# The last head pair of an attention stage, split in parts, and the hand-over to a rotated feed-forward layer

### Which function is being tuned?

```python
def attn(x, w_qkv, w_out):                 # 16 heads of 32, causal, float32
    q, k, v = split(x @ w_qkv)
    attn = softmax(where(causal, (q / sqrt(32)) @ k.T, NEG))
    return (attn @ v).reshape(b, s, 512) @ w_out

def ffn(x, SU_ug, SU_dp, Wscale_ug, Wscale_dp, W_up, W_gate, W_down):
    x = fwht(x * SU_ug) / 64
    up, gate = x @ W_up.T * (Wscale_ug[:2048] * 64), x @ W_gate.T * (Wscale_ug[2048:] * 64)
    x = fwht(silu(gate) * up * SU_dp) / 64
    return x @ W_down.T * (Wscale_dp * 64)

x = layernorm(x + attn(x, w_qkv, w_out))   # x: 4 x 1024 x 512
x = layernorm(x + ffn(x, ...))
```

### What does the change do?

The last pair's output is copied by ScalarE (even head) and VectorE (odd head) at once, and its sums are sent off before its heads. The reciprocals of the last two groups are split into a high and a low float32r part on VectorE before they are sent, and spread by one float32r product over 8 partitions (`select_r`). The residual and the last output product alternate by token tile instead of by half; the first two residuals come first. `mix(0)` moves ahead of the last pair's copy, `mix(1)` behind the layernorm, `high_wug(1)` behind the copies of the transformed input, and `low_wug(0)` ahead of two rotation parts. The q and k stacks of pairs 4 to 7 are loaded by head (12 DMAs for a pair instead of 6), and the loads of the last down weights and of the output weights move from before the loop into it.

```diff
 def load_inverse(kt):
-    sp.wait_ge(inverse_done, kt + 1)
+    sp.wait_ge(inverse_done, kt + 1 if kt < 2 else 3 * (kt - 1) + 2)
...
-    sp.dma_start(sums[kt % 2], sum_cols[kt % 2]).then_inc(inverse_ld[kt % 2], 16)
+    for part in range(2):
+        sp.dma_start(words(sums_parts[kt % 2][part * KT:(part + 1) * KT, :]),
+                     words(inverse_part[kt % 2][part][:, :])).then_inc(inverse_ld[kt % 2], 16)
 # store_o
+    if pair == PAIRED - 1:
+        sp.wait_ge(last_out, 1)
+        for one in range(2):
+            sp.dma_start(sum_cols[1][...], o_out[1][...]).then_inc(last_sums, 16)
 # loads
-    for row in range(3):
-        load_pair(pair + PAIRS, row)
+    for one in range(2):
+        for row in range(3):
+            load_head(2 * (pair + PAIRS) + one, row)
+    if g == 2 * PER_PAIR + 3:
+        sp.wait_ge(bf_done, BUTTERFLY)
+        sp.dma_start(wd_raw[3], io["wd"][3]).then_inc(wd_ld[3], 16)
+    if g == 3 * PER_PAIR + 3:
+        sp.wait_ge(consts_done, 1)
+        sp.dma_start(wo_raw, io["wout"]).then_inc(wo_ld, 16)
 # gpsimd
+low_wug(0)
 for r in rots_at(0):
     low_rot(r)
-low_wug(0)
 low_wug(1)
 # scalar
-pair_out(PAIRED - 1)
+act.wait_ge(pv_done, NT)
+act.wait_ge(o_st[1], 128)
+nc.scalar.copy(o_out[1][0:VW, :], psum[0:VW, ...]).then_inc(o_read, 1)
...
 high_wug(0)
-high_wug(1)
...
     nc.scalar.copy(xt[0][:, k, :], bank(k)).then_inc(xt_hi, 1)
+high_wug(1)
 # vector
 def inverse(kt):
...
     nc.vector.reciprocal(sum_cols[kt % 2], sum_cols[kt % 2]).then_inc(inverse_done, 1)
+    if kt >= 2:
+        nc.vector.tensor_copy(inverse_part[kt % 2][0][:, :], sum_cols[kt % 2]).then_inc(inverse_done, 1)
+        nc.vector.tensor_tensor(inverse_part[kt % 2][1][:, :], sum_cols[kt % 2],
+                                words(inverse_part[kt % 2][0][:, :]), ALU.subtract).then_inc(inverse_done, 1)
...
 row_item(AT[("inverse", 2, 0)])
+dve.wait_ge(pv_done, NT - LAG)
+mix(0)
+dve.wait_ge(pv_done, NT)
+nc.vector.tensor_copy(o_out[1][odd, :], psum[odd, ...]).then_inc(last_out, 1)
 o_low(2)
-residual_low(0)
 inverse(3)
-for t in range(1, TT):
+for t in range(TT):
     residual_low(t)
-dve.wait_ge(pv_done, NT)
-mix(0)
 # normalise the last group in two halves, then its low parts
-mix(1)
 # statistics and rstd of the four token tiles
+mix(1)
 # tensor
-mm = nc.tensor.matmul(out, select[:, :], sums[h % 2], start=True, stop=True)
+if h < 2:
+    mm = nc.tensor.matmul(out, select[0:KT, :], sums[h], start=True, stop=True)
+else:
+    mm = nc.tensor.matmul(out, select_r[:, :], sums_parts[h % 2], start=True, stop=True)
...
-for half in range(2):
-    for t in tiles: (residual of t)
-    pe.wait_ge(o_split, 2 + half)
-    for t in tiles:
-        product(t, KT - 1).then_inc(y_full, 1)
+residual(0)
+residual(1)
+for t in range(TT):
+    if t >= 2:
+        residual(t)
+    if t % 2 == 0:
+        pe.wait_ge(o_split, 2 + t // 2)
+    product(t, KT - 1).then_inc(y_full, 1)
```

More of the change, by code:

```diff
@@ L179, in build @@
         had = [sb(f"hadamard{s}", [P, P], F32R) for s in range(2)]
-        select = sb("select", [KT, P], F32)
+        select = sb("select", [2 * KT, P], F32)
+        select_r = sb("select_f32r", [2 * KT, P], F32R)
+        inverse_part = [[sb(f"inverse_part{part}_{s}", [P, QN * KT // P], F32R) for part in range(2)] for s in range(2)]
         neg = [sb(f"neg_max{s}", [P, 16], F32) for s in range(2)]
@@ L231, in build @@
         wo = [at(f"wo{s}", STACKS + s * 2048, [KT, D], F32R) for s in range(2)]
+        sums_parts = [at(f"sums_parts{s}", XR + 21504 + s * QN, [QN], F32R, 2 * KT) for s in range(2)]
         row_mask = at("row_mask", XR + 22528, [BANK])
@@ L278, in build @@
         qk_ld = [sem(f"qk_ld{s}") for s in range(PAIRS)]
+        head_ld = [[sem(f"{parity}_head_ld{s}") for s in range(PAIRS)] for parity in ("even", "odd")]
         max_ld = [sem(f"max_ld{s}") for s in range(4)]
@@ L285, in build @@
         o_st = [sem(f"o_stored{s}") for s in range(4)]
+        last_out, last_sums = sem("last_odd_head_read"), sem("last_sums_stored")
         inverse_done = sem("inverse_done")
@@ L375, in _, with load_head @@
                     sp.dma_start(dst[:, :], io[name]).then_inc(small_ld, 16)
-                def load_pair(pair, row):
-                    slot, h4 = pair // 2 % 2, 2 * (pair % 2)
-                    heads = slice(2 * pair * DH, 2 * (pair + 1) * DH)
+                def load_head(h, row):
+                    rows = slice(row * DH, (row + 1) * DH)
                     for stacks, dram, part in ((qs, q_dram, (0, 0, 1)[row]), (ks, k_dram, (0, 1, 0)[row])):
-                        sp.dma_start(words(stacks[slot][row * DH:(row + 1) * DH, h4:h4 + 2, :]),
-                                     dram[part, heads, :].rearrange("(h r) n -> r h n", r=DH)
-                                     ).then_inc(qk_ld[pair % PAIRS], 16)
+                        sp.dma_start(words(stacks[h // 4 % 2][rows, h % 4, :]), dram[part, h * DH:(h + 1) * DH, :]
+                                     ).then_inc(head_ld[h % 2][h // 2 % PAIRS], 16)
                 def load_pair_early(pair, row):
@@ L413, in store_o @@
                         sp.wait_ge(inverse_ld[kt % 2], 16 * (kt // 2))
+                    if pair == PAIRED - 1:
+                        sp.wait_ge(last_out, 1)
+                        for one in range(2):
+                            sp.dma_start(sum_cols[1][(row0 + one) * DH:(row0 + one + 1) * DH, :],
+                                         o_out[1][one * ODD_HEAD + DH:one * ODD_HEAD + VW, :]).then_inc(last_sums, 16)
                     for one in range(2):
@@ L416, in store_o @@
                         first = one * ODD_HEAD
-                        sp.dma_start(sum_cols[kt % 2][dst, :],
-                                     o_out[pair % 2][first + DH:first + VW, :]).then_inc(o_st[pair % 4], 16)
+                        if pair < PAIRED - 1:
+                            sp.dma_start(sum_cols[kt % 2][dst, :],
+                                         o_out[pair % 2][first + DH:first + VW, :]).then_inc(o_st[pair % 4], 16)
                         sp.dma_start(o_half[kt % 2][dst, :],
@@ L422, in load_inverse @@
                 def load_inverse(kt):
-                    sp.wait_ge(inverse_done, kt + 1)
+                    sp.wait_ge(inverse_done, kt + 1 if kt < 2 else 3 * (kt - 1) + 2)
                     if kt >= 2:
                         sp.wait_ge(rows_full, AT[("inverse", kt - 2, 0)] + 1)
-                    sp.dma_start(sums[kt % 2], sum_cols[kt % 2]).then_inc(inverse_ld[kt % 2], 16)
+                    if kt < 2:
+                        sp.dma_start(sums[kt % 2], sum_cols[kt % 2]).then_inc(inverse_ld[kt % 2], 16)
+                        return
+                    for part in range(2):
+                        sp.dma_start(words(sums_parts[kt % 2][part * KT:(part + 1) * KT, :]),
+                                     words(inverse_part[kt % 2][part][:, :])).then_inc(inverse_ld[kt % 2], 16)
                 sp.dma_start(wd_raw[2], io["wd"][2]).then_inc(wd_ld[2], 16)
@@ L452, in _ @@
                 staged_wait(sp, q_staged[2:] + k_staged[2:])
[L453 to L456, removed]
                 def load_wug(f):
@@ L645, in _ @@
                         nc.scalar.copy(wo[0][:, k, :], wo_raw[:, k, :]).then_inc(wo_hi, 1)
-                pair_out(PAIRED - 1)
+                act.wait_ge(pv_done, NT)
+                act.wait_ge(o_st[1], 128)
+                nc.scalar.copy(o_out[1][0:VW, :], psum[0:VW, OUT_BANKS[1] * BANK:OUT_BANKS[1] * BANK + QN]).then_inc(o_read, 1)
                 o_high(2)
@@ L668, in _ @@
                 high_wug(0)
-                high_wug(1)
                 act.wait_ge(small_ld, 64)
-                act.wait_ge(scales_done, 4)
+                act.wait_ge(scales_done, 5)
                 for t in range(TT):
@@ L765, in _ @@
                 dve.wait_ge(small_ld, 64)
+                nc.vector.tensor_copy(select_r[:, :], select[:, :]).then_inc(scales_done, 1)
                 nc.vector.tensor_scalar(su_ug[:, :], su_ug[:, :], float(D) ** -0.5, None, ALU.mult).then_inc(scales_done, 1)
                 nc.vector.tensor_tensor(ws[:, 0:FT], ws[:, 0:FT], su_dp[:, :], ALU.mult).then_inc(scales_done, 1)
-                dve.wait_ge(scales_done, 3)
+                dve.wait_ge(scales_done, 4)
                 nc.vector.tensor_scalar(ws[:, 0:FT], ws[:, 0:FT], float(INTER) ** -0.5, None,
@@ L772, in inverse @@
                 def inverse(kt):
-                    for pair in (2 * kt, 2 * kt + 1):
-                        dve.wait_ge(o_st[pair % 4], 64 * (pair // 4 + 1))
-                    nc.vector.reciprocal(sum_cols[kt % 2], sum_cols[kt % 2]).then_inc(inverse_done, 1)
+                    dve.wait_ge(o_st[2 * kt % 4], 64 * (kt // 2 + 1))
+                    if kt < KT - 1:
+                        dve.wait_ge(o_st[(2 * kt + 1) % 4], 64 * (kt // 2 + 1))
+                    else:
+                        dve.wait_ge(last_sums, 32)
```

(61 more changed lines are left out.)

### Where does the old version spend its time?

How to read it: one execution, slowest core, us unless ns; L and a number is a source line. 1 busy time by engine, 2 the same in 40 slices (tenths; PEclk the granted TensorE clock), 3 DMA queues, 4 the chain that set the end, 5 groups by cost and what they waited for, 6 DMA issues and landing times.

```text
span 326.5 us, 4326 instructions; the slowest of 8 cores (322.3 to 326.9 us)
## 1 busy us (share of the span) xinstructions
PE 311.9 (96%) x1581; PEld 230.5 (71%) x1581; DVE 178.1 (55%) x368; ACT 141.1 (43%) x209; POOL 177.9 (54%) x89
## 2 busy tenths in 40 slices
PE   4899999999999999999997999999999999999993
PEld 1688888876565555555665888888888888888882
DVE  0743616788666656662297777465564552322265
ACT  2235621215545545578648564545435444122210
POOL 4616299939999999991045075674665750000000
PEclk9699999999999999999999999999999999999998
DMA  5969999998735670132321042321311000000002
GB/s 66 294 168 210 397 216 222 263 276 295 199 87 113 133 157 18 26 123 83 97 66 65 23 164 73 112 83 64 128 67 64 0 2 0 0 2 1 1 32 96
DMA packets 14829, 36.63 MB, mean 112 GB/s; under 512 B 3844, under 2 KB 4696, under 8 KB 13784
## 3 DMA queue, kind: packets, MB, share of 16 engines
q1 hardware_dynamic: 14808, 36.36, 40.3%
HBM read 26.80 MB, written 5.24 MB: 98 GB/s over the span
## 4 chain that ended last, share of the span: by engine, by line
PE 86%; DVE 7%; DMA 3%; ACT 1%; SPq 1%; issue 1%; DVEq 0%
PE psum L1168 27%; PE psum L1075 11%; PE psum L1193 11%; PE psum L1004 8%; PE psum L971 7%; PE psum L1033 7%; PE psum L1057 6%; PE psum L1030 3%; DMA raw<-in_wqkv 2%; PE psum L1155 2%; PE psum L1061 1%; PE psum L1138 1%; DVE x_own_res_lo L849 1%; PE psum L995 1%; DVE stats L884 1%; DVE wug_mixed L845 1%
## 5 line engine op out<-in xcount | busy, mean ns | idle before, releaser
L1168 PE MATMUL psum<-xt,wug_part 128*128 128x512 f32 x384 | 90.1, 390 | 0.0
L1168 PEld LDWEIGHTS psum<-xt,wug_part 128*128 128x128 f32 x384 | 72.1, 188 | 15.6
L555 POOL TENSOR_TENSOR wug_part<-wug_mixed,wug_part 128x1024 fp32r<-128x1024 f32 x16 | 39.2, 2455 | 45.0 <-ACT wug_part L627 45.0
L634 ACT ACTIVATE probs<-psum 128x1024 f32<-128x1024 f32 (+1 forms) x40 | 37.6, 940 | 34.8 <-PE psum L1061 34.6
L797 DVE CUSTOM_DVE_ANT_0 masked_rows<-psum,row_mask 128x256 f32<-128x256 f32 (+1 forms) x64 | 34.2, 557 | 17.5 <-PE psum L1004 16.3
L1193 PE MATMUL psum<-wd_hi,h_part 128*128 128x512 f32 (+1 forms) x136 | 39.9, 376 | 0.0
L1075 PE MATMUL psum<-probs,v_all 128*33 128x512 f32 (+7 forms) x256 | 38.4, 413 | 0.0
L1004 PE MATMUL psum<-k_stacks,q_stacks 96*128 96x512 f32 (+1 forms) x96 | 36.9, 413 | 0.1
L845 DVE TENSOR_TENSOR wug_mixed<-wug_raw 128x512 f32<-128x512 f32 x32 | 30.6, 999 | 0.3 <-POOL wug_part L555 0.3
L910 DVE SCALAR_TENSOR_TENSOR hidden<-psum,ws_ug,silu 128x512 f32<-128x512 f32 x16 | 12.0, 752 | 34.3 <-PE psum L1168 32.8
L561 POOL TENSOR_TENSOR rot_part<-wd_raw,rot_part 128x512 fp32r<-128x512 f32 x16 | 21.1, 1320 | 15.2 <-ACT rot_part L656 15.2
(11 more groups left out here) (112 smaller groups left out, 423.6 us busy)
## 6 DMA issues: line engine op xcount, KB each, us to landing
wug_raw<-in_wug SPq DMA_DIRECT2D x16, 512.0 KB, 3.4
wd_raw<-in_wd SPq DMA_DIRECT2D x4, 1024.0 KB, 10.9
q_stacks<-q_parts SPq DMA_DIRECT2D x24, 128.0 KB, 3.8
k_stacks<-stage_k SPq DMA_DIRECT2D x24, 128.0 KB, 3.8
k_stacks<-k_parts SPq DMA_DIRECT2D x12, 256.0 KB, 5.0
q_parts<-stage_q SPq DMA_DIRECT2D x4, 512.0 KB, 11.0
k_parts<-stage_k SPq DMA_DIRECT2D x2, 1024.0 KB, 8.4
raw<-in_wqkv SPq DMA_DIRECT2D x7, 256.0 KB, 7.5
```

The lines of the kernel that those rows point to most:

```text
L555: nc.gpsimd.tensor_tensor(wug[f % 3][1], mixed_of(f), words(wug[f % 3][0]), ALU.subtract).then_inc(wug_done, 1)
L634: nc.scalar.activation(probs[g % NP][:, 0:n], bank(2 * (g % 2), n), ACT.Exp, scale=SCALE).then_inc(exp_done, 1)
L1168: mm = nc.tensor.matmul(bank(banks[f % 2]), wug[f % 3][wp][:, which, k, :], xt[xp][:, k, :], start=n == 0 and x == 0, stop=n == KT - 1 and ...
```

### How fast was the old version?

| | |
|---|---|
| Runs | 329.94, 333.58 and 374.09 us, median 333.58 |
| Profiled execution | 329.61 us, span of its slowest core 326.9 us, of the others 322.3 to 326.5 |
| TensorE busy | 311.9 us on the core of the page (span 326.5 us), 96% |
| VectorE, ScalarE, GpSimd busy | 178.1, 141.1, 177.9 us |
| Share of the chain that ended last | PE 86%, DVE 7%, DMA 3%, ACT 1%, DMA queue 1% |
| Granted TensorE clock | 0.987 to 0.998 of full speed over the cores |

### Did it help?

New time over old: 1.0065, so slower.

The changed kernel took 335.85 us in the median of 20 runs (330.43 to 371.66), the kernel before 329.94 us (20 runs). The ratio is 1.0065, with a 95% interval of 1.0036 to 1.0094: it became slower, where 327.0 us was forecast. The profiled execution took 331.53 us; its slowest core has a span of 329.7 us, the others 321.6 to 326.0 us.

What follows compares the result with a forecast made beforehand. TensorE was taken to set the pace through the loop into the output product, then a VectorE and ScalarE chain. Last products 2.5 us earlier and statistics right behind gave 3.2 us: from near 330 to 327.0 us, between 324.8 and 330.6.

Steps and rivals of the forecast that it cites:

- the loads head by head: Stack loads in the attention loop: said to cost only queue time there, counted as nothing.
- the spread that lies in the loop: Reciprocal sums of heads 8 to 11: float32r product, 0.235 us instead of 1.05, brings everything behind it forward 0.8 us.
- the two spreads of the reciprocal sums: Heads 8 to 11 and the last group: each a float32r product of 0.235 us, each saving 0.8 us.
- the last products: End of the output product: forecast to end about 2.5 us earlier in all.
- The last tile's statistics: After the output product: start right behind the last products, at about 171.6 instead of 174.76, 3.2 us gained.
- The second copy: Last pair's output copy, split over two engines: takes the second copy of 0.59 us off the chain.
- the wait of 0.60 us before the last products: TensorE's wait goes, as the first weight mixing no longer stands between spread and normalisation.
- the mixing of 1.28 us: Second weight mixing, given as 1.29 us: no longer delays the last tile's statistics.
- the 3.2 us forecast for the whole: Total gain to the start of the last tile's statistics, from executions near 330 us to about 327 us.
- The way to slower that was named: Second mixing on the chain (1.29 us), low weights holding TensorE 2.6 us: about 331 us; over 2% slower 0.03.

### Why was the prediction wrong?

**The main cause.** The prediction gave 327.0 us and the kernel became slower by 0.65%, because the change also moves the 1 MB load of the last down weights from before the attention loop into it, right ahead of the stack loads and the row maxima of a later head pair. The 4 KB of row maxima that the fifth pair's scores need then arrive late: TensorE waits 0.75 to 3.18 us on every core (on the slowest core the packets of this transfer begin only 4.2 us after its issue, while the loads issued ahead of it fill the DMA engines), and on four cores the granted clock falls to its lower level (1.2 of 2.4 GHz) behind the wait, which costs another 1.7 us. With that load and the output weights' load put back ahead of the loop, and all else of the change kept, the kernel took 327.02 us, 0.9896 of the kernel before (0.9834 to 0.9958), with no wait for a DMA in the loop. The kernel before with the new loads alone got the same waits, 0.64 to 3.69 us on all cores. With the output weights alone put back, so that only the down weights' load stayed in the loop, the waits stayed too (0.63 to 3.67 us); its time, 1.0024 of the kernel before (0.9982 to 1.0066), does not tell how much of the loss is this load's.

**The sum per core.** With both weight loads put back every core needs 85.5 to 85.6 us from its first score to its first output product. In the changed kernel core 0 needs 90.5: 85.6 + 3.18 of waiting + 1.7 of clock. Core 5 needs 88.7: 85.6 + 1.37 + 1.7. Core 6 waited 0.75 us, its clock stayed up, and it needs 86.5. Cores 2 and 4 do not fit this sum: they need 90.8 and 89.5 us after waits of 0.94 and 1.02 us, 4.2 and 2.9 us more than wait and loop explain, and this is the clock that fell behind their wait for the first pair's row maxima. On the cores whose clock fell, the losses are larger than what the rest of the change gains, and the slowest core sets the time.

**The step that failed.** The prediction counted nothing for the loads in the loop, as "the loads head by head cost only queue time". For the loads head by head this was right, and too cautious: twelve transfers instead of six did no harm, and no core waited for a k stack (the k parts of a head pair), while some cores had waited up to 1.1 us for one before, and three still waited 0.6 to 0.7 us with the rest of the change and loads by pair (one profiled execution each). But the same part of the diff moves two loads of 1 MB, and the prediction never priced these. The profile before had the rows for it: the fifth pair's row maxima were issued at 107.34 us, behind six stack loads, and used at 114.12, which leaves 6.8 us, and the 1 MB loads of the down weights took 7.5 to 13.2 us from issue to landing on that core. The wait that was put at nothing measured 0.75 to 3.18 us, and 1.7 us of clock behind it on four cores. The bytes ahead of the small transfer decide, more than its time of issue: with six stack loads instead of twelve it was issued earlier, and TensorE went on 7.5 to 8.5 us after the issue instead of 4.4 to 5.9.

**The steps that held, and their sizes.** From the first output product to the last tile's statistics 1.93 us were gained, where the prediction had 2.4 (its 3.2 less 0.8 for the spread that lies in the loop). It priced each of the two spreads of the reciprocal sums, now one float32r product, like one of a row of 33, at 0.235 us. This term was mis-sized: alone, such a product takes 0.42 us on the chain, so each spread saved 0.63 us of its 1.05 instead of 0.8. This is what the last products lack: they end 1.53 us earlier where 1.7 was forecast for this stretch. The last tile's statistics do start right behind its products now, 0.08 us later, as forecast, but this was worth 0.40 us and not 0.7, as they had stood only 0.48 us behind them before. The second copy, the wait of 0.60 us before the last products and the mixing of 1.28 us left the chain as forecast. Hand-over, spread and the head-by-head loads together gave 0.0104 x 331 = 3.4 us once the weights were out of the loop. That this is near the 3.2 us forecast for the whole is in part luck, as it comes from other parts: 1.93 us of hand-over, 0.63 of the spread in the loop, and the k stacks that are no longer waited for.

**The way to slower that was named**, the second mixing on the chain and the second tile's low weights holding TensorE, was not it. The second mixing lies in VectorE's idle time between layernorm and transform, the low weights of the second tile were ready at 190.10 us while TensorE was still at the first tile's products, and the gate and up products took 95.1 us before and after.

**The clock.** In the changed kernel the granted clock fell behind the fifth pair's waits of 1.37, 2.25, 2.34 and 3.18 us, with the same loss of 1.7 us each time, and stayed up behind those of 0.75 to 1.02 us. The length of the wait alone does not decide it, though. At the first pair of the same execution the clock fell behind 1.40 and 1.56 us and stayed down for 10.2 and 6.8 us. With the load moved behind the row maxima it fell behind 1.26 us on one core and stayed up behind 1.97 us on another; a third waited 3.97 us at the next pair and lost another 3.8 us behind it. The Trainium skill, "TensorE: Matmul & The Clock Gate", section "HAM oscillation — how this bites in real kernels", describes matmuls that run at half clock behind a wait for a DMA; these rows agree.

**Open.** Whether a small transfer that is issued from another engine's queue would pass the bytes ahead of it was not tried. On some cores the first pair's row maxima were late as well: in the changed kernel TensorE waited 0.30 to 1.56 us for them on four cores. The moved load is issued over 40 us later and cannot delay them in that execution; with both weight loads put back the longest such wait was 0.32 us, in one profiled execution of each kernel. What sets it is not known, and so it is open whether the change has a part in what cores 2 and 4 lost.

### What carries over to other kernels?

When a diff moves a large load, look for the small transfers issued behind it that gate an engine, and price them by the bytes ahead of them, not by their own size or their time of issue. A load that is not needed for a long time belongs in a stretch where nothing small and urgent follows it. A short wait of TensorE can cost more than its length, as the granted clock can fall behind it.

### What did the runs show of the hardware that I had not expected?

A 4 KB transfer let TensorE go on only 4.4 to 5.9 us after its issue when a 1 MB load and twelve stack loads had been issued ahead of it, and 7.5 to 8.5 us after it with six stack loads; without the 1 MB load its packets began 1.3 to 1.4 us after the issue. The clock fell behind waits as short as 1.26 us and stayed up behind one of 1.97 us; where it fell behind waits of 1.37 to 1.56 us, it cost 1.7 to 4.2 us, more than the wait itself.
